# A chain of attention and FFN stages: finer waits for weights in three stages, and statistics taken in the tail of an FFN

**Profiler page.** The page is one execution under the profiler, slowest core; times in us unless marked ns, Lnnn a source line. Parts: engine busy times, 40 slices in busy tenths (PEclk is TensorE's granted clock), DMA queues, the critical chain, the costliest instruction groups (busy, mean ns, idle before and its releaser), DMA issues. The chain is left out here.

```text
span 2214.9 us, 35952 instructions
## 1 busy us (share of the span) xinstructions
PE 1848.5 (83%) x11943; PEld 1453.6 (66%) x11943; DVE 1669.6 (75%) x4281; ACT 1172.2 (53%) x2203; POOL 1065.2 (48%) x922
## 2 busy tenths in 40 slices
PE   4888877967888789977997997996996579999856
PEld 3666663746666667755775885765884467777734
DVE  6989974879999777766777776676777856777787
ACT  3777754237777665534555653334554245666332
POOL 4899851228899746542554763401664321111022
PEclk9999999979999989988998998998997879999977
DMA  4000000000000034405442542002540010000000
GB/s 124 1 1 1 1 4 9 3 1 1 1 1 1 1 74 128 117 13 125 129 118 51 146 126 63 1 0 39 138 125 29 1 50 1 2 1 1 1 1 20
DMA packets 57186, 91.47 MB, mean 41 GB/s; under 512 B 8664, under 2 KB 19736, under 8 KB 56880
## 3 DMA queue, kind: packets, MB, share of 16 engines
q1 hardware_dynamic: 57008, 89.25, 15.2%
HBM read 87.34 MB, written 1.88 MB: 40 GB/s over the span
## 5 line engine op out<-in xcount | busy, mean ns | idle before, releaser
L1047 POOL TENSOR_TENSOR unit_hid_low<-unit_hid,unit_hid_high 128x512 fp32r<-128x512 f32 x272 | 353.0, 1298 | 275.1 <-ACT unit_hid_high L1223 275.1
L806 DVE SCALAR_TENSOR_TENSOR pk_chosen<-bank,pk_least,pk_sums 128x1024 f32<-128x1024 f32 x256 | 325.1, 1272 | 46.4 <-issue 37.2
L670 ACT COPY pk_sums<-bank 128x1024 f32<-128x1024 f32 x256 | 261.0, 1021 | 125.3 <-PE bank L568 125.0
L568 PE MATMUL bank<-pk_pick,pk_sim_both 128*128 128x512 f32 x512 | 191.5, 456 | 104.8 <-DVE pk_chosen L806 104.7
L484 POOL TENSOR_TENSOR pk_chosen<-pk_chosen 128x1024 f32<-128x1024 f32 (+1 forms) x126 | 265.4, 2109 | 13.7 <-DVE pk_chosen L806 13.7
L1104 PE MATMUL bank<-unit_x_high,units_high 128*128 128x512 f32 x544 | 221.4, 407 | 22.0 <-ACT unit_gact L1216 8.3
L1105 PE MATMUL bank<-unit_x_low,units_high 128*128 128x512 f32 x544 | 216.7, 398 | 0.0
L1106 PE MATMUL bank<-unit_x_high,units_low 128*128 128x512 f32 x544 | 216.4, 398 | 0.0
L1223 ACT CAST unit_hid_high<-unit_hid 128x512 fp32r<-128x512 f32 x272 | 166.8, 613 | 64.0 <-DVE unit_hid L1371 32.0
L568 PEld LDWEIGHTS bank<-pk_pick,pk_sim_both 128*128 128x128 f32 x512 | 78.9, 193 | 162.3 <-DVE pk_chosen L806 126.0
L583 PE MATMUL bank<-ident,pk_chosen 128*128 128x128 f32 x1152 | 149.6, 276 | 0.0
(11 more groups left out here) (419 smaller groups left out, 4498.8 us busy)
## 6 DMA issues: line engine op xcount, KB each, us to landing
unit_comb<-comb_dram SPq DMA_DIRECT2D x136, 256.0 KB, 3.3
unit_comb<-comb_dram SPq DMA_DIRECT2D x272, 128.0 KB, 3.2
raw<-in_geglu_units SPq DMA_DIRECT2D x3, 774.0 KB, 7.2
raw<-in_swiglu_units SPq DMA_DIRECT2D x3, 768.0 KB, 9.6
dh_w<-in_de_w SPq DMA_DIRECT2D x1, 1024.0 KB, 6.1
out_x<-x_res SPq DMA_DIRECT2D x1, 1024.0 KB, 5.1
raw<-in_geglu_units SPq DMA_DIRECT2D x1, 967.5 KB, 10.8
raw<-in_swiglu_units SPq DMA_DIRECT2D x1, 960.0 KB, 12.7
```

What stands on the lines that cost most here:

```text
L568: ins = nc.tensor.matmul(sums_ps[:, 2 * b + e, :], both[:, i % 2, h, :], pk.pick[:, e * PK_K // 2:(e + 1) * PK_K // 2, :].rearrange("p i j ...
L670: nc.scalar.copy(sums_sb[:, b, :].rearrange("p (e n) -> p e n", e=2), sums_ps[:, 2 * b:2 * b + 2, :]).then_inc(sums_out.sem, 1)
L806: nc.vector.scalar_tensor_tensor(chosen[:, h, :].rearrange("p (e n) -> p e n", e=2), sums_ps[:, 2 * b:2 * b + 2, :], least2[:, i % 2, h:h ...
L1047: nc.gpsimd.tensor_tensor(hid_low[:, i % HB, :], hid[:, i % HB, :], hid_high[:, i % HB, :].bitcast(FP32), ALU.subtract).then_inc(hidden.se ...
```

**Timings so far.**

- Three runs: 2214.89, 2212.02, 2211.18 us; median 2212.02
- Profiled execution: 2216.96 us, span 2214.9 us
- TensorE (PE), weight loads: 1848.5 us (83%), 1453.6 us (66%)
- VectorE, ScalarE, GpSimd: 1669.6 (75%), 1172.2 (53%), 1065.2 us (48%)
- Mean granted TensorE clock: 0.93 of full
- Transfers: 91.47 MB, 41 GB/s mean

**Task.**

```python
# random features: q, k of 16 heads with 8 dimensions, 32 features
Q, K, V = split(x @ q_w + q_b), split(x @ k_w + k_b), split(x @ v_w + v_b)
feature(y) = exp(y @ proj.T - 0.5 * sum(y * y)) / sqrt(32)
attn = causal_sum(feature(q), feature(k), v) / causal_sum(feature(q), feature(k), 1)
x = x + gamma * normalised(attn @ out_w + out_b + xn) + beta
# rope: two query heads and one key head of 128 dimensions
q, k = rotate(xn @ Wq, cos, sin), rotate(xn @ Wk, cos, sin)
x = x + causal_softmax(q @ k.T) @ (xn @ Wv) @ Wo
# FP4 FFN, adds half of its result to x
# decay: gates z = xn @ Wa + ba, values xn @ Wv, 16 heads of 64 dimensions
# every layer starts with the mean and variance of each token of x
```

**Change tried.** The random-feature stage counts its four broadcast rows apart: TensorE and VectorE wait for the five other transfers, GpSimd and the first `read_values` for the rows. Rope's transfers are issued in another order, with the two tables in halves (seven in place of five), and are waited for in three parts. In decay TensorE's transposes stand ahead of its wait. The FFN before decay takes the statistics of x itself: 12 tiles ahead of its last two additions and four behind them. The base values of the new semaphores are moved on at the end of each function as for the others (not shown).

```diff
@@ COUNTERS
+    rows_loaded ro_first_in ro_rest_in            (three semaphores more)
@@ favor_attention
-        n_loads = 16 * (len(loads) + len(rows))
+        n_loads, n_rows = 16 * len(loads), 16 * len(rows)
+        rows_loaded = k.counter("rows_loaded")
...
             for to, name in rows:
-                sp.dma_start(to[:], a[name].to_broadcast([P, P])).then_inc(loaded.sem, 16)
+                sp.dma_start(to[:], a[name].to_broadcast([P, P])).then_inc(rows_loaded.sem, 16)
...
-            pool.wait_ge(loaded.sem, loaded.at(n_loads))
+            pool.wait_ge(rows_loaded.sem, rows_loaded.at(n_rows))
             pool.wait_ge(n_.transposed.sem, n_.transposed.at(NG))
...
             def read_values(g):
+                if g == 0:
+                    dve.wait_ge(rows_loaded.sem, rows_loaded.at(n_rows))
                 dve.wait_ge(v_ps.sem, v_ps.at(g + 1))
@@ rope_attention
         def load(sp):
-            for to, name in ((w, "ro_w"), (wv, "ro_wv"), (wo, "ro_wo"), (cos, "ro_cos"), (sin, "ro_sin")):
-                sp.dma_start(to[:], a[name]).then_inc(loaded.sem, 16)
+            sp.dma_start(w[:], a["ro_w"]).then_inc(loaded.sem, 16)
+            for to, name in ((cos, "ro_cos"), (sin, "ro_sin")):
+                sp.dma_start(to[:, 0:512], a[name][:, 0:512]).then_inc(first_in.sem, 16)
+            sp.dma_start(wv[:], a["ro_wv"]).then_inc(rest_in.sem, 16)
+            for to, name in ((cos, "ro_cos"), (sin, "ro_sin")):
+                sp.dma_start(to[:, 512:T], a[name][:, 512:T]).then_inc(rest_in.sem, 16)
+            sp.dma_start(wo[:], a["ro_wo"]).then_inc(rest_in.sem, 16)
...
-            pe.wait_ge(loaded.sem, loaded.at(80))
+            pe.wait_ge(loaded.sem, loaded.at(16))
             pe.wait_ge(set_up.sem, set_up.at(1))
...
+                pe.wait_ge(rest_in.sem, rest_in.at(64))
                 pe.wait_ge(x_in.sem, x_in.at(b + 1))
...
-            dve.wait_ge(loaded.sem, loaded.at(80))
+            dve.wait_ge(first_in.sem, first_in.at(32))
             with dve.Fori(0, B) as b:
                 n = 0
                 for half in range(2):
+                    if half == 1:
+                        dve.wait_ge(rest_in.sem, rest_in.at(64))
@@ fp4_ffn(k, f4, last)
                 if i >= 2:
                     add(i - 2)
+            if not last:
+                nc.vector.drain()
+                measure(k, range(NT - 2 * S))
             add(NS - 2)
             add(NS - 1)
+            if not last:
+                nc.vector.drain()
+                measure(k, range(NT - 2 * S, NT))
+    k.measured = not last
@@ decay_heads
+            n_.tensor(pe)
             pe.wait_ge(loaded.sem, loaded.at(48))
-            n_.tensor(pe)
@@ program
-        fp4_ffn(k, f4)
+        fp4_ffn(k, f4, last=False)
         decay_attention(k, a)
-        fp4_ffn(k, f4)
+        fp4_ffn(k, f4, last=True)
```

More of the change, by code:

```diff
@@ L68 @@
     comb_in_0 comb_in_1 comb_in_2 comb_in_3 comb_in_4
-    loaded set_up f4_loaded f4_cleared f4_scaled f4_rounded f4_turned dh_loaded
+    rows_loaded ro_first_in ro_rest_in loaded set_up f4_loaded f4_cleared f4_scaled f4_rounded f4_turned dh_loaded
     x_in
@@ L1882, in favor_attention @@
     loaded.passed(n_loads)
+    rows_loaded.passed(n_rows)
     set_up.passed(1)
@@ L2124, in rope_attention @@
      out_t, out_t_out, out, added) = [k.counter(n) for n in names]
+    first_in, rest_in = k.counter("ro_first_in"), k.counter("ro_rest_in")
     H, R = RO_H, RO_H + 1
@@ L2386, in rope_attention @@
     f4.passed()
-    loaded.passed(80)
+    loaded.passed(16)
+    first_in.passed(32)
+    rest_in.passed(64)
     set_up.passed(1)
@@ L2547, in passed, with fp4_ffn @@
             self.k.counter(name).passed(n)
-def fp4_ffn(k, f4):
+def fp4_ffn(k, f4, last):
     nc = k.nc
```

**Outcome.** The edit saved 0.52% of the run time.

The changed kernel takes 2203.63 us (median of six runs, 2198.06 to 2208.16); the kernel before took 2213.12 us on the same chip (six runs, 2211.18 to 2216.03). The ratio is 0.9948, 95% interval 0.9935 to 0.9961: 11.5 us less (8.6 to 14.4). The forecast was 2204.1. The number is close, but one term of it was too small by nearly 3 us, one rests on a race that can be lost, and the profiled execution gained 2.5 us in a place that the prediction had at 0.

The account below looks back on a forecast made before the run. No engine bounds the kernel throughout; three short starts of TensorE wait for transfers. Random features 4.9, rope 1.1 and decay 1.9 sum to 7.9 us, from a median of 2212.02 to 2204.1 us; range 2201 to 2210.

Parts of the forecast that it names:

- Random features, 4.9 us: Random-feature stage: waiting for five transfers lets VectorE's first square precede GpSimd's add; first map earlier, gain 4.9 us, ends 0 and 5.0.
- half-clock case: Random-feature stage: with TensorE at half clock throughout, the first square would come at 338.9, just too late.
- Rival 1: Random-feature stage: the first square loses its race with GpSimd's add; total gain 3.0 us, 2209.0; chance 0.24.
- Rope, 1.1 us: Rope: TensorE waits only for ro_w and the mask, first rotation 1.1 us earlier; gain 1.1 us, bounds 0.5 and 2.5.
- FFN tail: First FFN: 12 tiles measured between additions 5 and 6, covered by ScalarE's release of TensorE; cost 0, without cover 0.4 us.
- Decay, 1.9 us: Decay: earlier statistics and hoisted transposes start the gate projection at 1784.2 instead of 1786.17; gain 1.9 us, ends 0 and 3.5.
- Rival 4: Rope and decay: the clock helps there as well; total gain 10.5 us, 2201.5; chance 0.04.
- rival 2: Decay: random features win, but the last normalised tile is caught behind GpSimd's L2890; total gain 6.0 us, 2206.0; chance 0.14.
- the early case: Decay: nothing holds VectorE's normalisation; first tile starts at 1777.9, the last at 1780.7, a margin of 2.4 us.
- the late one: Decay: GpSimd's memset and mask hold the normalisation; first tile about 1780.0, last 1782.8, still 0.45 us in time.
- Small edits, 0: Whole kernel: three more semaphores initialised beside the input load cost 0; a few already satisfied waits 0 to 0.1 us each.
- its own sign: Whole kernel: if stages before, between and behind move by more than a microsecond, the clock has moved and the sum is untested.

**Why the prediction came out, step by step.**

**Random features, 4.9 us: right, and a race.** The first map came 5.3 us sooner, the first square 0.8 us ahead of the add (0.6 foreseen), the second ended 0.56 us behind it, and the second map was 5.67 us behind the first, as worked out. The price of the projections at full clock was near: 1.88 us for four passes, 1.7 foreseen, 3.30 before. What the prediction missed is the other side of the race. It took GpSimd's start from the earlier trace rows as fixed and hung the race on TensorE's clock; fv_beta's landing varies by 2 us between profiles (3.5 to 5.7, leaving out the kernel that issues the rows first). With the square at 9.0 us the race was lost at 3.5 us of landing and won at 5.4. Nor was the clock as sure as it took it to be: of the six profiles with this edit and the rows behind the weights, two had the projections at 1.00 (square at 7.9 us), the four others at 0.60 to 0.69 (8.94 to 9.0 us, which is the prediction's half-clock case). So the full 4.9 us were in part luck. Rival 1 had its 0.24 for the clock alone; with random features alone it is what happened.

**Rope, 1.1 us: the mechanism right, the size a little high in this profile.** TensorE started 0.47 us behind the mask, not 0.2, so 0.8 us at the first rotation. The first scores came only 0.55 us sooner, the clock being half beyond the first projection (until 13.5 us behind the issue of ro_w; 13.8 before). In four other profiles with the edit the first scores came at 25.1 us, 1.7 sooner than in the kernel before, and the 24 projections took 12.3 us in place of 13.1. But they also took 12.3 in two profiles without it (random features alone, the semaphores alone), with first scores at 25.87 and 26.35. So of the 1.7 us the edit gives 0.7 to 1.2, and the rest is where the clock happened to rise.

**FFN tail: right.** Addition 6 is 0.5 us later ahead of the last down projection (0.4 foreseen), and the last down projection was still released by ScalarE, 0.62 us idle as in the earlier trace rows. This cost 0.

**Decay, 1.9 us: the start near, the size wrong.** The gate projection started 2.6 us sooner in place of 2.0, mostly because the block began earlier: dh_wv was issued 3.05 us behind the start of the last addition, not 3.5. Its landing was the 4.1 us foreseen. The step that failed is "its own time is the same". I took the gate projection's duration from a stretch at half clock and moved it unchanged. With both edits the clock rose 0.5 us ahead of it and fell back 2.9 us into it: 6.85 us became 4.70. The value projection gained 4.75 us, the term's upper bound was 3.5. Rival 4 had named the clock, but with the rise in the value projections and a chance of 0.04. The values come at 13.9 to 14.6 us in three of the four other profiles with both edits in this form (15.94 in the fourth), and the 32 passes take 4.7 to 6.0 us in all four; they take 6.85 in all eight that lack an edit. The runs show that both edits are needed, and that the clock is what makes the second part. Why it is granted only then stays open: the idle time ahead of the transposes (4.4 us against 6.6 to 7.3) goes with it, and no run varied that alone.

**Decay's last tile (rival 2): not caught.** L235 ended at 1771.87, 1.0 us before L2912 began. Of the two cases the truth lay between. The first tile was held by the memset: it took 1.12 us (1767.81 to 1768.93, the memset until 1768.85; a free tile takes 0.33). The mask behind the memset held the fourth: 0.66 us, 1769.17 to 1769.83, the mask until 1769.75. The others took 0.33 or 0.34 us (the second 0.93, queued behind the first), so the last tile started at 1771.54, 6.9 us behind the last addition, between the early case (6.3) and the late one (8.4). L207 is no test of the memset, since it started 0.21 us ahead of it; its 0.30 us in place of 0.17 end 0.03 us behind the cast dh_ident that ran beside it (1766.79 to 1767.08). By the Trainium skill (SBUF — State Buffer, Who interferes with whom) a `tensor_scalar` from SBUF may contend with GpSimd. The trace agrees: the two held tiles end 0.08 us behind the GpSimd instruction beside them.

**Small edits, 0: open.** The product-key stage ahead of all edits was 2.5 us shorter. In the kernel before, the granted clock was 0.57 from 288 to 292 us, in the changed one 1.00; nothing in that stage was edited. The kernel with only the semaphores shows the 1.00 too, and 1.2 us there, with a ratio too near 1 to decide. The semaphores go with the shorter stage in eight profiles of nine; by what path they would move the clock, no run shows.

**The sum.** The steps as measured give 5.3 + 0.8 + 4.75 = 10.9 us in place of 7.9, near the 11.5 of the ratio. But the prediction had said that the sum is not tested if stages ahead, between and behind move by more than a microsecond. They did (-2.5, +1.1, -2.2), so by its own sign only the steps are tested, not the total. The forecast of 2204.1 met 2203.63 so closely by two errors on opposite sides: over six runs the kernel before has its median at 2213.12, 1.1 us above the one I started from, and the medians lie 9.5 us apart, 1.6 more than the sum. That it met the number so closely is luck. The single edits come to 3.5, 4.6 and 3.8 us by their ratios, 12 together, though the first of them lost its race: each of these has an uncertainty of 3 us, and the first two hold the unexplained part of the product-key stage. The steps within each stage, not these ratios, carry the attribution; even the stage marks are rough, for in the kernel with only the semaphores they give decay 3.6 us that no edit explains.

**What to carry to other kernels.**

When two engines meet at the same memory, work out both arrival times and how much each varies, a transfer's landing among them; if a microsecond hangs on the order, fix it with a wait that costs nothing, as GpSimd's wait for the first square. Do not move a TensorE duration unchanged to another moment: price it at both granted clocks, and look in the trace where the clock rises and falls and not only at its mean. And test the parts of a change together as well as apart: two edits gave 0 and 1.2 us alone and 4.7 together.

**What the runs showed of the hardware.**

- A VectorE multiply of SBUF data that comes behind a GpSimd add of SBUF tensors waits for the whole of that instruction (it lasted up to 4.46 us, free 0.69), and is let in between two queued ones. It works the other way round too: an add that came 0.20 us behind the square took 4.87 us in place of 4.50. With pieces of 128x512 the squares lasted 0.69 to 1.75 us, at 5.4 to 5.9 us for four pieces in place of 4.5; a piece takes 1.26 us beside nothing and up to 1.78 behind a square.
- Two of twelve normalised tiles (a `tensor_scalar` from SBUF, 0.33 us free) were held, by a memset and by a mask of GpSimd, until 0.08 us behind its end.
- fv_beta, a row broadcast to all partitions (64 KB), landed 3.5 to 5.7 us behind its issue, 3.5 to 3.8 in the four profiles of one series; a plain 64 KB transfer in the same queue in 2.0.
- 32 passes of 128x16 took 6.85 us at a granted clock of 0.50 in eight profiles. In one of these TensorE had no gap for 10.3 us, transposes and then the passes, and the clock did not rise. In the six with 4.4 us of idle time ahead of the transposes the clock was full for part of the passes, which took 4.3 to 6.0 us.
